# Attention in one tiling mode of two 64-row halves, with the inverse softmax sums applied in the projection stage

**Profiler page.** The page is one execution under the profiler, slowest core; times in us unless marked ns, Lnnn a source line. Parts: engine busy times, 40 slices in busy tenths (PEclk is TensorE's granted clock), DMA queues, the critical chain, the costliest instruction groups (busy, mean ns, idle before and its releaser), DMA issues. The chain is left out here.

```text
span 5598.5 us, 88334 instructions
## 1 busy us (share of the span) xinstructions
PE 5360.9 (96%) x31032; PEld 5108.0 (91%) x31032; DVE 3769.9 (67%) x5933; ACT 3923.0 (70%) x5629; POOL 2099.7 (38%) x1028
## 2 busy tenths in 40 slices
PE   8989979999999999999999999999897889999999
PEld 7879968999999999999999999999887888989898
DVE  4456667777777777777777777777554545655655
ACT  6755537888888888888888888888726754434353
POOL 0013325666666666666666666666400000000000
PEclk9999979999999999999999999999999999999999
DMA  4468852122131221312213131131185431111111
GB/s 131 129 182 274 268 168 48 31 46 41 31 56 31 48 39 31 56 31 50 37 31 56 31 51 36 31 56 31 38 272 144 126 75 30 52 35 47 39 39 47
DMA packets 516707, 419.22 MB, mean 75 GB/s; under 512 B 342896, under 2 KB 497200, under 8 KB 506672
## 3 DMA queue, kind: packets, MB, share of 16 engines
q1 hardware_dynamic: 488432, 379.21, 28.9%
q10 hardware_dynamic: 27840, 34.37, 1.8%
HBM read 252.72 MB, written 160.43 MB: 74 GB/s over the span
## 5 line engine op out<-in xcount | busy, mean ns | idle before, releaser
L845 POOL TENSOR_TENSOR a_e_lo<-a_e_full,a_e_hi 128x768 fp32r<-128x768 f32 x864 | 1939.7, 2245 | 1298.3 <-ACT a_e_hi L855 1298.3
L918 DVE TENSOR_REDUCE a_mx_part<-a_ps_m 128x2 f32<-128x768 f32 x1700 | 1628.5, 958 | 729.7 <-PE a_ps_m L980 716.6
L886 ACT ACTIVATE a_e_full<-a_ps_s 128x768 f32<-128x768 f32 x1728 | 1405.2, 813 | 467.3 <-PE a_ps_s L998 467.3
L855 ACT ACTIVATE a_e_hi<-a_e_full 128x768 fp32r<-128x768 f32 x1728 | 1450.3, 839 | 0.0
L998 PE MATMUL a_ps_s<-a_q,a_k_hi 113*128 113x384 f32 x3456 | 1170.0, 339 | 1.7 <-DVE a_mx_part L918 1.7
L998 PE MATMUL a_ps_s<-a_q,a_k_lo 113*128 113x384 f32 x3456 | 1167.1, 338 | 0.0
L1012 PE MATMUL a_ps_o<-a_e_hi,a_v 128*97 128x384 f32 x3456 | 916.0, 346 | 5.1 <-ACT a_o_t L861 3.8
L980 PE MATMUL a_ps_m<-a_k_hi,a_q 112*128 112x384 f32 x3400 | 881.2, 340 | 33.7 <-DMA a_q<-q_lo 28.5
L1012 PE MATMUL a_ps_o<-a_e_lo,a_v 128*97 128x384 f32 x3456 | 882.1, 336 | 0.0
L911 DVE TENSOR_TENSOR a_e_lo<-a_e_full,a_e_hi 128x768 fp32r<-128x768 f32 x864 | 831.8, 963 | 36.6 <-ACT a_e_hi L855 36.6
L998 PEld LDWEIGHTS a_ps_s<-a_q,a_k_hi 113*128 113x128 f32 x3456 | 649.6, 188 | 22.8 <-issue 2.2
(11 more groups left out here) (147 smaller groups left out, 7158.2 us busy)
## 6 DMA issues: line engine op xcount, KB each, us to landing
local<-c_res ACTq DMA_DIRECT2D x192, 168.0 KB, 2.3
v<-n_v SPq DMA_DIRECT2D x24, 1152.0 KB, 7.1
a_v<-v SPq DMA_DIRECT2D x32, 864.0 KB, 14.8
a_k_hi<-k_hi SPq DMA_DIRECT2D x63, 432.0 KB, 6.8
a_k_lo<-k_lo SPq DMA_DIRECT2D x63, 432.0 KB, 16.0
c_band_raw<-in_taps SPq DMA_DIRECT2D x768, 24.0 KB, 2.0
c_x_raw<-in_x_conv SPq DMA_DIRECT2D x96, 144.0 KB, 2.2
n_xc<-in_x_tok SPq DMA_DIRECT2D x24, 576.0 KB, 6.7
```

What stands on the lines that cost most here:

```text
L845: pool.tensor_tensor(e_lo[:, e], e_full[:, e], f32(e_hi[:, e]), ALU.subtract).then_inc(lo_pool, 1)
L855: act.activation(e_hi[:, slot(par, n)], e_full[:, slot(par, n)], ACT.Copy).then_inc(e_hi_made, 1)
L886: act.activation(e_full[:, slot(par, n)], ps_s[:, n % 2, :, 0:CHUNK], ACT.Exp, scale=float(HD) ** -0.5).then_inc(e_made, 1)
L918: dve.tensor_reduce(mx_part[:, par, t, 2 * pair:2 * pair + 2], max_bank(h, u), AX.X, ALU.max).then_inc(mx_red[u % 2], 1)
```

**Old kernel.**

| | before |
|---|---|
| time, median of 3 runs | 5597.0 us (5596.05 to 5604.52) |
| the profiled execution | 5600.54 us, span 5598.5 us |
| TensorE matmul busy | 5360.9 us, 96%, 31032 matmuls |
| TensorE weight loads busy | 5108.0 us, 91% |
| ScalarE busy | 3923.0 us, 70% |
| VectorE busy | 3769.9 us, 67% |
| GpSimd busy | 2099.7 us, 38% |
| mean granted clock of TensorE | 0.984 |
| 780 to 4010 us (attention): PE, ACT, DVE, POOL busy | 3195.41, 2710.49, 2458.44, 1935.63 us |
| 4010 to 4170 us (projection): PE, ACT, DVE busy | 140.47, 51.64, 80.61 us |

**Computes.**

```python
qkv = _layernorm(x_flat, ln_gamma, ln_beta) @ qkv_w.T + qkv_b     # 4 x 2304 tokens x 1152
q, k, v = qkv split into 8 heads of 48
q = q + _layernorm(depthwise conv of x, 7 x 7)
attn = jax.nn.softmax(jnp.einsum('bhnd,bhmd->bhnm', q, k) * 48 ** -0.5, axis=-1)
out = jnp.einsum('bhnm,bhmd->bhnd', attn, v)                       # 32 times 2304 x 2304
out = x_flat + out @ proj_w.T + proj_b
```

**Modification.** A step of attention now takes two chunks of 384 queries and one tile of 128 keys, with one chunk on each half of the rows of the array (partitions 0 to 63 and 64 to 127). Every matmul of the stage has at most 64 rows, and the two of a pair write to different PSUM banks. The scores are three pairs (k_hi q_hi, k_hi q_lo, k_lo q_hi), the maxima one pair, the products four pairs: the keys of a tile are halved over the rows, and as both halves add into the same bank they are taken in two turns, straight and crossed. The rows of k and q are now loaded to both halves; v in DRAM has 112 columns a head (48 high, a one, zeros, 48 low). ScalarE takes a second exponential from PSUM, rounded, where it copied the first one. The low part of each step is halved between GpSimd and VectorE. The row of maxima is turned on VectorE and reaches its place by eight small transfers. The result leaves undivided, channels first; its low half is added in DRAM by an accumulating transfer that GpSimd issues, and the sums go to DRAM beside it. The projection stage loads the sums, inverts them, stores them split in hi and lo, and for each chunk spreads the inverses over the channels with a matmul and multiplies; its transposes are gone.

The lines below are the core of the diff. Where a function was written anew only its new lines are shown, as the old ones stand above.

```diff
+ONE, LOW = HD, 64
+VW = LOW + HD
...
-        v = sb("v", [P, 2, NT, HEADS, 2, HD])
+        v = sb("v", [P, 2, NT, HEADS, VW])
...
+            pool.memset(v[:], 0.0).then_inc(v_filled, 1)
+            pool.wait_ge(v_filled, 1)
+            pool.memset(v[:, :, :, :, ONE:ONE + 1], 1.0).then_inc(v_filled, 1)
...
+def attend_stage(nc, q_in, k_in, v_in, out, sums, nb=B):
 
     NHEAD = nb * HEADS
     KT = N // P
+    PAIRS = NCH // 2
+    STEPS = PAIRS * KT
     LAG = 4
+    FULLS, SLOTS = 4, 7
     KB = 64
+    HT = N // 2 // P
+    UNITS = HT * NCH
+    THIRD = UNITS // PAIRS
+    MAX_FROM = 28
     AHEAD = STEPS - MAX_FROM
+    TAKE_AT, ADD_AT = LAG, LAG + 5
+    assert UNITS == STEPS and THIRD < AHEAD
...
+    def unit_at(h, n):
+        g, u = (h + 1, n - MAX_FROM) if n >= MAX_FROM else (h, n + AHEAD)
+        return (g, u) if 0 <= g < NHEAD else None
+    def ended_at(h, n, late):
+        for at, whose in ((n - late, h), (n - late + STEPS, h - 1)):
+            if at > 0 and at % KT == 0 and at <= STEPS and 0 <= whose < NHEAD:
+                return whose * PAIRS + at // KT - 1
+        return None
...
+        q_hi = sb("q_hi", [P, 2, N // 2], F32R)
+        q_lo = sb("q_lo", [P, 2, N // 2], F32R)
         k_hi = sb("k_hi", [P, 2, N], F32R)
         k_lo = sb("k_lo", [P, 2, N], F32R)
+        v = sb("v", [P, 2, KT, VW], F32R)
+        e_full = sb("e_full", [P, FULLS, 2, CHUNK])
         e_hi = sb("e_hi", [P, SLOTS, 2, CHUNK], F32R)
         e_lo = sb("e_lo", [P, SLOTS, 2, CHUNK], F32R)
+        o_t = sb("o_t", [VW, 2, 2, CHUNK])
+        mx_part = sb("mx_part", [P, 2, 2, HT, NCH])
+        mx = sb("mx", [P, 2, 32], F32R)
+        mx_t = sb("mx_t", [P, 2, 32])
 
         ps_s = psum("ps_s", [P, 2, 2, 512])
+        ps_o = psum("ps_o", [P, 2, 512])
         ps_m = psum("ps_m", [P, 2, 512])
...
+            def row(g, j):
+                turn = g * PAIRS + j
+                sp.wait_ge(mx_turned, turn + 1)
+                at_least(sp, row_in, turn * 128)
+                for x in range(2):
+                    to = f32(q_hi[x * KB + HD:x * KB + HD + 1, g % 2, j * CHUNK:(j + 1) * CHUNK]).rearrange("o (t r n) -> o t r n", t=3, n=32)
+                    for r in range(4):
+                        sp.dma_start(to[:, :, r], mx_t[32 * r + 3 * x:32 * r + 3 * x + 3, turn % 2]).then_inc(row_in, 16)
+            def store(turn):
+                sp.wait_ge(o_out, turn + 1)
+                at_least(sp, stored, turn * 16)
+                at_least(sp, sum_stored, turn * 16)
+                sp.dma_start(result(turn), o_t[0:HD, turn % 2].rearrange("p x n -> p (x n)")).then_inc(stored, 16)
+                sp.dma_start(sums_v[turn // PAIRS, turn % PAIRS].unsqueeze(0),
+                             o_t[ONE:ONE + 1, turn % 2].rearrange("p x n -> p (x n)")).then_inc(sum_stored, 16)
...
+            load(0)
             row(0, 0)
             for h in range(NHEAD):
                 if h + 1 < NHEAD:
                     load(h + 1)
                 if h:
+                    store(h * PAIRS - 1)
                 row(h, 1)
+                store(h * PAIRS)
+                row(h, 2)
+                store(h * PAIRS + 1)
+                if h + 1 < NHEAD:
+                    row(h + 1, 0)
+            store(NHEAD * PAIRS - 1)
...
+            def lo_of(h, n):
+                pool.wait_ge(e_hi_made, h * STEPS + n + 1)
+                at_least(pool, o_done, h * STEPS + n - SLOTS + 1)
+                e = slot(h, n)
+                pool.tensor_tensor(e_lo[:, e, 0], e_full[:, full(h, n), 0], f32(e_hi[:, e, 0]), ALU.subtract).then_inc(lo_pool, 1)
+            def add_low(turn):
+                pool.wait_ge(stored, (turn + 1) * 16)
+                at_least(pool, added, turn * 16)
+                pool.dma_start(result(turn), o_t[LOW:VW, turn % 2].rearrange("p x n -> p (x n)"), accum_op=ALU.add).then_inc(added, 16)
...
+            def exponentials(h, n):
+                step, e = h * STEPS + n, slot(h, n)
+                act.wait_ge(s_done, step + 1)
+                at_least(act, lo_dve, step - FULLS + 1)
+                at_least(act, lo_pool, step - FULLS + 1)
+                act.activation(e_full[:, full(h, n)], ps_s[:, n % 2, :, 0:CHUNK], ACT.Exp, scale=float(HD) ** -0.5).then_inc(e_made, 1)
+                at_least(act, o_done, step - SLOTS + 1)
+                act.activation(e_hi[:, e], ps_s[:, n % 2, :, 0:CHUNK], ACT.Exp, scale=float(HD) ** -0.5).then_inc(e_hi_made, 1)
+            def take_out(turn):
+                act.wait_ge(o_done, (turn + 1) * KT)
+                at_least(act, stored, (turn - 1) * 16)
+                at_least(act, sum_stored, (turn - 1) * 16)
+                at_least(act, added, (turn - 1) * 16)
+                act.activation(o_t[:, turn % 2], ps_o[0:VW, :, 0:CHUNK], ACT.Copy).then_inc(o_out, 1)
...
+            def lo_of(h, n):
                 dve.wait_ge(e_hi_made, h * STEPS + n + 1)
                 at_least(dve, o_done, h * STEPS + n - SLOTS + 1)
+                e = slot(h, n)
+                dve.tensor_tensor(e_lo[:, e, 1], e_full[:, full(h, n), 1], f32(e_hi[:, e, 1]), ALU.subtract).then_inc(lo_dve, 1)
+            def maxima(g, u):
+                i, piece = divmod(u, NCH)
+                number = g * UNITS + u
                 if u == 0:
+                    at_least(dve, mx_folded, (g - 1) * PAIRS)
+                dve.wait_ge(m_done, number + 1)
+                dve.tensor_reduce(mx_part[:, g % 2, :, i, piece:piece + 1], max_banks(number), AX.X, ALU.max).then_inc(m_free, 1)
+            def fold(g, j):
+                turn = g * PAIRS + j
+                dve.wait_ge(m_free, g * UNITS + (j + 1) * THIRD)
+                at_least(dve, mx_turned, turn - 1)
+                dve.tensor_reduce(mx[:, turn % 2, 0:6].rearrange("p (x t) -> p x t", x=2), mx_part[:, g % 2, :, 3 * j:3 * j + 3],
+                                  AX.X, ALU.max).then_inc(mx_folded, 1)
+            def turn_row(g, j):
+                turn = g * PAIRS + j
+                at_least(dve, row_in, (turn - 1) * 128)
+                dve.wait_ge(mx_folded, turn + 1)
+                dve.transpose(mx_t[:, turn % 2], f32(mx[:, turn % 2])).then_inc(mx_turned, 1)
...
+            def maxima(g, u):
+                i, piece = divmod(u, NCH)
+                number = g * UNITS + u
                 if u == 0:
+                    pe.wait_ge(q_k_hi_in, (g + 1) * 64)
+                at_least(pe, m_free, number - 2 if number < AHEAD else number)
+                bank = max_banks(number)
+                for x in range(2):
+                    last = pe.matmul(bank[:, x], q_hi[half(x), g % 2, i * P:(i + 1) * P],
+                                     k_hi[half(x), g % 2, piece * CHUNK:(piece + 1) * CHUNK], start=True, stop=True)
+                last.then_inc(m_done, 1)
+            def scores(h, n, part):
+                p, t = divmod(n, KT)
+                cols, keys = slice(p * CHUNK, (p + 1) * CHUNK), slice(t * P, (t + 1) * P)
+                if part == 0:
+                    if t == 0:
+                        pe.wait_ge(row_in, (h * PAIRS + p + 1) * 128)
+                    at_least(pe, e_hi_made, h * STEPS + n - 1)
+                    if h == 0 and n < 2:
+                        pe.wait_ge(m_free, AHEAD)
+                if part == 1 and n == 0:
+                    pe.wait_ge(lo_in, (h + 1) * 64)
+                k, q, rows = ((k_hi, q_hi, HD + 1), (k_hi, q_lo, HD), (k_lo, q_hi, HD))[part]
+                for x in range(2):
+                    last = pe.matmul(ps_s[:, n % 2, x, 0:CHUNK], k[half(x, rows), h % 2, keys], q[half(x, rows), h % 2, cols],
+                                     start=part == 0, stop=part == 2)
+                if part == 2:
+                    last.then_inc(s_done, 1)
+            def products(h, n, turn):
+                p, t = divmod(n, KT)
+                crossed = (n + turn) % 2
+                if turn == 0:
+                    if n == 0:
+                        pe.wait_ge(v_in_sem, (h + 1) * 16)
+                    if t == 0:
+                        at_least(pe, o_out, h * PAIRS + p)
+                    pe.wait_ge(e_hi_made, h * STEPS + n + 1)
+                    pe.wait_ge(lo_dve, h * STEPS + n + 1)
+                    pe.wait_ge(lo_pool, h * STEPS + n + 1)
+                else:
+                    pe.wait_ge(o_half, h * STEPS + n + 1)
+                for part in (e_hi, e_lo):
+                    for rows in range(2):
+                        x = rows ^ crossed
+                        last = pe.matmul(ps_o[0:VW, x, 0:CHUNK], v[half(rows, KB), h % 2, t], part[half(rows, KB), slot(h, n), x],
+                                         start=t == 0 and not crossed and part is e_hi,
+                                         stop=t == KT - 1 and not crossed and part is e_lo)
+                last.then_inc(o_done if turn else o_half, 1)
+            def body(h, main, prev):
                 for n in range(STEPS):
```

(103 more changed lines are left out.)

412 lines of the change are left out of this document (107 added, 305 removed).

**Outcome.** New time over old: 1.0052, so slower.

| | before | changed |
|---|---|---|
| time, median | 5598.94 us (5596.05 to 5604.52) | 5629.34 us (5621.28 to 5635.39, 4 runs) |
| ratio | | 1.0052, 95% interval 1.0036 to 1.0068 |
| span of the profiled execution | 5598.5 us | 5622.4 us |

What follows compares the result with a forecast made beforehand. TensorE bound attention before; afterwards TensorE, ScalarE and VectorE tie near 1.43 us a step, plus 0.05 for taking results out and 0.17 for gaps: 1.65 us. (1.845 - 1.65) x 1728 = 337 us saved: 5260 us, 5080 to 5440.

Steps and rivals of the forecast that it cites:

- Pairs of 64-row matmuls side by side: Attention, TensorE: two matmuls on the array's halves run at the same time, eight pairs a step, 8 x 0.176 = 1.41 us.
- The case in which they don't, 7270 us: Attention, TensorE: pairs don't overlap, a step is 16 x 0.176 = 2.82 us; any slower outcome was given 0.11.
- ScalarE's two exponentials at the cost of exponential and copy: Attention, ScalarE: two exponentials a step cost the same as exponential and copy, about 0.71 + 0.73 = 1.44 us.
- About half of 0.949 us: Attention, VectorE: its half of the low part, which with 0.958 us for maxima makes an estimated 1.43 us a step.
- 0.17 us for gaps between tied engines: Attention: added to each step since three tied engines coupled by few buffers won't mesh without gaps, giving 1.65 us.
- GpSimd's accumulating stores may stall behind the load of v, within my range: Attention, GpSimd: a possible stall given no size of its own, counted as inside 5080 to 5440 us.
- Projection I count as even: Projection stage: fewer transposes but a round trip of inverses ahead of it, taken as no change in time.
- The gain of 0.195 us a step: Attention: a step falls from 1.845 to 1.65 us, over 1728 steps 337 us saved.
- The tie that was forecast: Attention: TensorE, ScalarE and VectorE all need near 1.43 us a step.

**Why the prediction was wrong.**

The prediction was 337 us saved, 5260 us; the kernel took 5629.34 us, 0.5% more than before. The main cause: in attention VectorE's half of the low part (the rounding remainder of the exponentials) was shut out while GpSimd made its half, so that VectorE became the slowest engine at 1.84 us a step, where 1.65 had been forecast. With GpSimd's half left out, VectorE's fell from 950 to 549 ns and the kernel took 5176 us.

- **Pairs of 64-row matmuls side by side: right.** A pair starts every 0.18 us, as one matmul did before. The Trainium skill (TensorEngine Tiling (Array Packing), Key Properties), which says that tiles run in parallel, agrees with this trace. The case in which they don't, 7270 us, did not occur.
- **ScalarE's two exponentials at the cost of exponential and copy: right.** The second starts 0.71 us after the first, as the copy did.
- **"About half of 0.949 us" for VectorE's half of the low part: this step failed.** It measured 0.950 us on average. Undisturbed it took 0.55 us, itself more than half; the rest is waiting for GpSimd. The half was taken from a row in which VectorE had started ahead of GpSimd. In the changed kernel GpSimd starts its half as soon as the second exponential is there, while VectorE is mostly in a reduction and a step behind; VectorE then starts second, and its operation ends 0.42 us after GpSimd's however early it began. The prediction added 0.17 us for gaps between tied engines; it did not ask what the two that share a piece of work do to each other. The Trainium skill has the rule (SBUF — State Buffer, Who interferes with whom): a VectorE instruction with two SBUF inputs and a GpSimd instruction that reads SBUF exclude each other, the one that issues second waits for the whole of the first, and a reduction is not touched. The traces agree but for some 0.13 us: VectorE's 0.55 us end 0.42 us after GpSimd's in one order, GpSimd's operation is stretched from 1.01 to 1.32 us in the other, and the reduction stays at 0.95 us in both.
- **"GpSimd's accumulating stores may stall behind the load of v, within my range": the cause was named, its size missed.** Without the transfer and the wait ahead of it (and so without the products with the low part of v) the kernel took 5238 us, 391 less. With the wait alone it took 5334 us, 96 more than with neither. The issue, 0.81 us of GpSimd's time in the same step as a fold of the maxima (a short reduction on VectorE every 18 steps), keeps VectorE in second place after the fold has put it there: with an accumulating issue to a place of its own, and no wait, the kernel took 5544 us. Both together also let GpSimd's work pile up once a head; one half of VectorE's then takes 3.1 to 5.0 us, TensorE waits, and its granted clock was at the lower level (1.2 GHz) for 130 us of attention. That is worth at most 57 us, by an estimate (130 us less 41 steps at the 1.785 us of the others). Issued 12 steps later, with all work in place, the kernel took 5257 us, the projection's loss (below) still in it.
- **"Projection I count as even": wrong by 63 us in the trace.** Its matmul stretch went from 145 to 208 us, since VectorE waited for a load that was queued behind a store that waited for VectorE. With the two VectorE steps swapped the stretch was 134 us and the kernel took 5544 us, 85 us less. Another 18 us went to the gap ahead of the projection, 21 to 39 us, in which the sums are loaded, inverted, stored and loaded again.
- **The gain of 0.195 us a step was there to be had, and more.** With the transfer moved and the projection's order swapped the kernel took 5184 us, 7.3% less than before; attention then takes 2783 us for 1728 steps, 1.61 us each against the 1.65 us forecast. That the two are so close is in part luck: VectorE's half takes 0.62 us there, not 0.47, and the 0.17 us for gaps was a guess. The tie that was forecast is there: between 1000 and 2000 us ScalarE is busy for 944 us, VectorE for 927 and TensorE's matmuls for 946.

So the tiling did what it promised, and two orders of work that the change set took it back. Not settled in full is why sharing the low part by whole steps, as before the change, took 6045 us with the new tiling. The same shutting out is seen, at up to 2.5 us, and TensorE, waiting for it, was at the lower granted clock for some 710 of 3576 us of attention; but the steps outside those stretches are longer too, 1.98 us, and how that adds up was not worked out.

**What to carry to other kernels.**

When a piece of elementwise work is split between VectorE and GpSimd with both operands in SBUF, count the two one after the other, and look which of them starts first; the same work took 1.50 us a step here where VectorE started first, and 1.84 us on average where GpSimd mostly did. In a loop of engines that are tied, place rare extra work (a fold, an issue from GpSimd) where no other extra work falls, and try several places: 12 steps were worth 372 us. And when an engine's program order puts a wait for a load ahead of work that a store waits for, check that the load isn't queued behind that store.

**What the runs showed of the hardware that was not expected.**

- A plain store took GpSimd 0.54 us to issue, an accumulating one of the same shape 0.81 us, and with nothing else changed the kernel took 5251 and 5544 us.
- VectorE's subtraction of two SBUF operands (384 columns, 0.55 us undisturbed) ended 0.42 us after GpSimd's did, however long it had been under way, 4.66 us behind five of GpSimd's in one case; one of 768 columns (0.95 us undisturbed) ended 0.81 us after.
- A 384-column subtraction on VectorE took 0.55 us undisturbed, not half of the 0.95 us for 768, so by these two rows 2 x 0.55 - 0.95 = 0.15 us of it does not depend on the columns (an estimate).
